# Last mixture of experts: first token groups loaded before the stage boundary, later parts judged with two banks, their ranking interleaved with tiles, one weight step

**Profiler page.** The page is one execution under the profiler, slowest core; times in us unless marked ns, Lnnn a source line. Parts: engine busy times, 40 slices in busy tenths (PEclk is TensorE's granted clock), DMA queues, the critical chain, the costliest instruction groups (busy, mean ns, idle before and its releaser), DMA issues. The chain is left out here.

```text
span 1652.2 us, 32544 instructions
## 1 busy us (share of the span) xinstructions
PE 1404.0 (85%) x10212; PEld 1307.7 (79%) x10212; DVE 937.6 (57%) x2531; ACT 797.2 (48%) x2316; POOL 527.7 (32%) x708
## 2 busy tenths in 40 slices
PE   3799999999996899975799998989966968678990
PEld 2799989999996899964599997979945945477980
DVE  7655466888545434543655556443437894366662
ACT  4211124444336877764444445466646643356540
POOL 2300007777424355542000000413340003255745
PEclk7899999999998899996899999989967999799995
DMA  6200000111301544310000000013313400123542
GB/s 229 64 1 1 1 8 23 27 27 27 119 22 60 170 126 115 103 54 18 0 1 1 1 1 1 30 50 102 88 29 62 114 26 20 44 85 104 142 129 73
DMA packets 102527, 95.01 MB, mean 58 GB/s; under 512 B 12616, under 2 KB 94164, under 8 KB 100960
## 3 DMA queue, kind: packets, MB, share of 16 engines
q1 hardware_dynamic: 90080, 64.27, 12.9%
q0 software_dynamic: 12288, 28.73, 6.5%
HBM read 46.42 MB, written 36.70 MB: 50 GB/s over the span
## 5 line engine op out<-in xcount | busy, mean ns | idle before, releaser
L1313 POOL DMA_INDIRECT slots<-U,m_slot_at x180 | 175.4, 974 | 374.3 <-DVE m_slot_at L1238 206.7
L1049 PE MATMUL m_pre<-m_xg,m_own 128*128 128x128 f32 x1888 | 257.8, 281 | 24.9 <-DVE m_h L1275 14.7
L1049 PEld LDWEIGHTS m_pre<-m_xg,m_own 128*128 128x128 f32 x1888 | 236.9, 197 | 29.0 <-issue 26.4
L1141 ACT ACTIVATE m_h<-m_pre,m_own 128x128 f32<-128x128 f32 x572 | 164.0, 373 | 60.4 <-PE m_pre L1049 60.2
L1669 PE MATMUL at_mixed<-at_v,at_probs 128*128 128x130 f32 x1296 | 178.1, 276 | 3.1 <-DVE at_normed L1767 2.3
L1669 PEld LDWEIGHTS at_mixed<-at_v,at_probs 128*128 128x128 f32 x1296 | 173.6, 192 | 7.8 <-ACT at_probs L1731 3.6
L1731 ACT ACTIVATE at_probs<-at_scores 128x384 f32<-128x384 f32 x216 | 105.4, 491 | 145.5 <-PE at_scores L1685 144.0
L1744 DVE TENSOR_REDUCE at_peaks<-at_sampled 128x1 f32<-128x512 f32 (+1 forms) x180 | 113.0, 636 | 57.9 <-PE at_sampled L1652 57.5
L1322 POOL DMA_INDIRECT U<-results,m_slot_at x108 | 103.7, 960 | 120.6 <-DMA results<-m_y 53.0
L1061 PE MATMUL m_out<-out_a,m_h 128*128 x744 | 100.4, 279 | 0.4 <-issue 0.3
L697 ACT ACTIVATE l_probs<-l_scores 126x384 f32<-126x384 f32 x96 | 47.2, 491 | 104.2 <-PE l_scores L576 104.2
(11 more groups left out here) (408 smaller groups left out, 3475.7 us busy)
## 6 DMA issues: line engine op xcount, KB each, us to landing
m_x_in<-slots SPq DMA_DIRECT2D x62, 256.0 KB, 3.6
results<-m_y SPq DMA_DIRECT2D x62, 256.0 KB, 2.5
slots<-zeros SPq DMA_DIRECT2D x3, 2048.0 KB, 15.7
l_queries<-l_parts SPq DMA_DIRECT2D x256, 18.0 KB, 1.8
slots<-U,m_slot_at POOLq DMA_INDIRECT x180, 2.2
dc_down_high<-dc_split POOLq DMA_DIRECT2D x8, 312.0 KB, 5.4
dc_down_low<-dc_split POOLq DMA_DIRECT2D x8, 312.0 KB, 9.0
X<-in_x SPq DMA_DIRECT2D x4, 576.0 KB, 5.4
```

The source lines that it names most:

```text
L1049: last = pe.matmul(pre[n % 2][:, c * 128:(c + 1) * 128], own[n % RING][:, c * 128:(c + 1) * 128], xg[n % RING][:, :], start=True, stop=True)
L1141: last = act.activation(h[n % HELD][:, c * 128:(c + 1) * 128], pre[n % 2][:, c * 128:(c + 1) * 128], act_func, bias=own[n % RING][:, HID + ...
L1313: pool.indirect_dma_start(slots[b], bass.IndirectOffsetOnAxis(ap=slot_at[b][k][:, n:n + 1], axis=0), tokens[b][:, n, :], None).then_inc(la ...
```

**Timings so far.**

- median of 3 runs: 1650.34 us (1649.76 to 1650.55)
- time of the profiled execution: 1654.21 us
- its span in the trace: 1652.2 us
- busy, share of the span: PE 85%, DVE 57%, ACT 48%, POOL 32%
- mean granted clock of PE: 0.926
- `m7` stage after the boundary: from 1424.7 us to the end

**Task.**

```python
x = x + conv_3(_ln_c(x), ...)              # the layer before, called the woven stage here
t = _to_tokens(x)
# L3_ffn on _ln_t(t):
router_logits = x @ router_w
probs = softmax(router_logits)
routing_weights, selected_experts = top_k(probs, 2)
routing_weights = routing_weights / routing_weights.sum(axis=-1, keepdims=True)
combine = zeros((T, E)).at[arange(T)[:, None], selected_experts].add(routing_weights)
h = silu(x @ w1[e]) * (x @ w3[e]) * combine[:, e]
out = sum over e of h @ w2[e]
x = _from_tokens(t + out, x)
```

**Patch.** The changed kernel differs in five places.

1. SP issues the first two loads of `m_x_in` of `m7` inside the woven stage (`early_groups=2`). The two buffers are allocated in space that is free there.
2. The planned distance of a send in the woven stage goes from 1.3 to 1.0, which places 24 rather than 22 of part 0's sends there.
3. Parts that aren't led (parts 1 and 2 of `m7`) are judged with two banks.
4. The planned start of part 2's judging goes from 26 to 20 behind that of part 1, and the exponentials of the weights from `END + 14` to `END + 34`.
5. The chains on DVE of parts that aren't led yield after every two instructions (`pause`), so that expert tiles can be ordered between them. This also acts on part 2 of `m1`; `m3` has no such part.

```diff
-    def __init__(self, judge_at, parts, rank_at, banks, end, sends_from, send_at, send_gap, weigh_after=0.0):
+    def __init__(self, judge_at, parts, rank_at, banks, end, sends_from, send_at, send_gap, weigh_after=0.0, early_groups=0, between_parts=26.0):
...
-        return lead.judge_at(b, t) if b < led else from_end + 26.0 * (b - led) + t
+        return lead.judge_at(b, t) if b < led else from_end + between_parts * (b - led) + t
...
-                if n >= turned_banks:
-                    pe.wait_ge(rows_copied, n - turned_banks + 1)
+                held_banks = 2 if b >= led else turned_banks
+                if n >= held_banks:
+                    pe.wait_ge(rows_copied, n - held_banks + 1)
...
             link = Chain(dve, step[b])
+            beside, at = b >= max(led, 1), 0.0
+
+            def pause(gap):
+                nonlocal at
+                if beside:
+                    at += gap
+                    yield at
+
...
+            at = judged_at[b] + 1.0
             dve.wait_ge(measured[b], 1)
             stat = stats[b]
             link(dve.tensor_tensor(total[b][:, :], stat[:, :, 1], stat[:, :, 4], ALU.add))
             link(dve.tensor_tensor(apart[b][:, :], stat[:, :, 1], stat[:, :, 4], ALU.subtract))
+            yield from pause(0.24)
...
+                yield from pause(0.4)
                 link(dve.tensor_reduce(peak[b][k][:, :], source[:, :, :], AX.X, ALU.max))
                 link(dve.tensor_tensor(near[b][:, :, :], source[:, :, :], per_token(peak[b][k][:, :]), ALU.is_equal))
+                yield from pause(0.4)
...
             for k in range(top):
+                yield from pause(0.7)
                 link(dve.tensor_tensor(near[b][:, :, :], place[b][:, :, :], pick[b][k][:, :, :], ALU.mult))
                 link(dve.tensor_reduce(slot[b][k][:, :], near[b][:, :, :], AX.X, ALU.add))
+                yield from pause(0.7)
                 last = dve.tensor_copy(slot_at[b][k][:, :], slot[b][k][:, :])
...
             for i in range(groups[b]):
-                yield expert_at[b] + max((i - 2) * G, i * 0.1 - 2) * COST
+                if b == 0 and i < early_groups:
+                    yield lead.end - 0.5 + 0.1 * i
+                else:
+                    yield expert_at[b] + max((i - 2) * G, i * 0.1 - 2) * COST
...
-        lead = Lead(lambda b, t: PLAN["judge"][t], 1, (PLAN["rank"],), 1, END, 0, PLAN["send"], 1.3, weigh_after=END + 14.0)
+        lead = Lead(lambda b, t: PLAN["judge"][t], 1, (PLAN["rank"],), 1, END, 0, PLAN["send"], 1.0, weigh_after=END + 34.0, early_groups=2, between_parts=20.0)
...
+            room_of(ahead, "above_in_3", FILTERS + OUT - taken)
+            seventh.x_in.extend(ahead.enter_context(nc.sbuf_tensor(f"m7_x_in{u}", [128, GROUP, C], F32)) for u in range(2))
```

More of the change, by code:

```diff
@@ L878, in mixture @@
     led = lead.parts if lead else 0
+    early_groups = lead.early_groups if lead else 0
+    between_parts = lead.between_parts if lead else 26.0
     turned_banks = lead.banks if lead else 2
@@ L1203, in part @@
             yield judged_at[b] + 4.5
+            at = judged_at[b] + 4.5
             raw = rows[b][:, :, C:JUDGED]
@@ L1227, in part @@
             yield rank_at[b] + 1.0
+            at = rank_at[b] + 1.0
             dve.wait_ge(ranked[b], 1)
@@ L1241, in part @@
             yield rank_at[b] + 6.0
+            at = rank_at[b] + 6.0
             link(dve.scalar_tensor_tensor(ends[b][:, :], starts[b][:, :], 1.0 / 128, tiles_of[b][:, :], ALU.mult, ALU.add))
             link(dve.tensor_tensor(past[b][:, :, :], every(ends[b][0:1, :], groups[b] * G), along(P("tile_number", rows=1, width=groups[b] * G), E), ALU.is_le))
+            yield from pause(0.5)
             link(dve.tensor_reduce(passed[b][:, :], past[b][:, :, :], AX.X, ALU.add))
@@ L1481, in finish @@
                 allocate(b, lambda n, shape, dt=F32: s.ctx.enter_context(nc.sbuf_tensor(n, shape, dt)))
-            x_in[:] = [s.sb(f"x_in{u}", [128, G, C]) for u in range(XIN)]
+            x_in.extend(s.sb(f"x_in{u}", [128, G, C]) for u in range(len(x_in), XIN))
             xg[:] = [s.sb(f"xg{u}", [128, 128]) for u in range(RING)]
@@ L1518, in _ @@
                         sp.wait_ge(delivered, 16 * NT)
-    return Mixture(allocate, banks, engines, finish, rows_copied, slots_ready)
+    return Mixture(allocate, banks, engines, finish, rows_copied, slots_ready, x_in)
 def attention(nc, P, XN, X, follow):
```

4 lines of the change are left out of this document (3 added, 1 removed).

**Estimate beforehand.** PE was taken as the bound, losing some 40 us at the last stage's start to waits and half clock. Terms 5.3 + 0.8 + 6.9 + 1.7 + 1.3 = 16.0 us off the median 1650.34 gave 1634.3 us, range 1630.5 to 1642.

**After the run.** Faster: a run takes 0.55% less time than it did.

| | median | lowest to highest | runs |
|---|---|---|---|
| before | 1650.34 us | 1649.76 to 1654.98 | 5 |
| changed | 1641.98 us | 1640.31 to 1644.27 | 5 |

The ratio is 0.9945, with a 95% interval from 0.9929 to 0.9961. The kernel became 8.4 us faster. 16.0 us were predicted, and the time lies 0.02 us inside the upper edge of the range (1642). The profiled execution of the changed kernel took 1641.29 us, with a span of 1639.5.

The account below looks back on a forecast made before the run.

Parts of the forecast that it names:

- A: Start of the last stage, up to pre 0: early loads and two banks remove PE's wait for the load, 5.3 us.
- clock: Pre 0 and pre 1: without the hole at the boundary PE reaches full clock earlier, 0.8 us, bounds 0 and 2.
- B: Pre 0 to pre 14: part 1's divided chains and moved exponentials shorten waits, 6.9 us, bounds 1.8 and 9.4.
- C: Part 2's judging: two banks remove waits for the copy, 1.7 us, bounds 1.2 and 2.
- D: Part 2's chains, from pre 20 on: waits for h fall from 8.0 to 6.8 us, 1.3 us gained, bounds -1 and 3.
- The counting waits for `picked`, 0.8: Term of D: in part 2 PE's counting waits 0.8 us for the picks from DVE.
- The nine weight instructions put 0.7 in its place: Term of D: on DVE the slot chain's 1.3 us goes, and the nine weight instructions cost 0.7 instead.
- The waits only move: Rival on B and D: ACT's work and the counting's wait keep h's pace; 9.6 us gained, 1640.7 us; chance 0.20.
- The early loads hold the boundary: Rival at the woven stage's end: added sends wait, the boundary moves, 6.1 us lost, 1640.4 us; chance 0.07.
- Part 1's sends become what PE waits for: Rival on part 1's sends: they start later, 4 us of reserve remain, kernel may become slower; chance 0.03.
- `m1`, put at nothing: Part 2 of m1, where DVE's chains are divided too: no gain expected, bounds -0.5 and 0.5.

Follow-up runs that it names:

- before_third: The kernel before, unchanged, profiled a third time: 1650.26 us.
- only_loads: Kernel before plus only the early loads and the send distance of 1.0; one bank, undivided chains, old planned times: 1651.13 us, ratio 0.9994.
- banks_plan: no_pauses without the early loads, so two banks and both new planned times, 22 sends in the woven stage: 1649.0 us, ratio 0.9984.
- no_pauses: The changed kernel with DVE's chains undivided, all else of the change kept: 1642.1 us, ratio 0.9946.
- loads_banks: only_loads plus two banks for judging; no pauses, old planned times of part 2 and of the exponentials: 1644.29 us, ratio 0.9948.
- weights_early: no_pauses with the exponentials of the weights back at their old planned time, END + 14: 1641.92 us, ratio 0.9947.
- before_again: The kernel before, unchanged, profiled a second time: 1655.41 us beside 1652.18, ratio 1.0023.

**Why the prediction was right, and where it was wrong.**

The gain was forecast as 16.0 us and measured as 8.4, and the time is inside the range by 0.02 us, while the five executions lie from 1640.31 to 1644.27. That it lies inside is luck. Right were the direction and step A; the sum was too large for the reasons below.

The table has each step by its marks, against both bases. Judging of part 2 costs 4.5 us over the floor there (tiles 16 to 18 take 3.71, 3.01 and 2.15) and 3.5 in the changed kernel (tiles 12 to 14: 3.11, 2.53, 2.21).

| step | predicted | against the predicting profile | against before_third |
|---|---|---|---|
| A, to pre 0 | 5.3 | 6.8 | 6.4 |
| clock, in pre 0 and pre 1 | 0.8 | part of B | part of B |
| B, pre 0 to pre 14 without judging | 6.9 | 33.6 - (29.8 - 3.5) = 7.3 | 4.4 |
| C, judging of part 2 | 1.7 | 1.0 | 1.0 |
| D, pre 14 to pre 32 without judging | 1.3 | -2.0 | -2.0 |
| sum | 16.0 | 13.1 (end mark 12.8) | 9.8 (end mark 9.6) |

- **A was right.** Two tiles back to back, sends and loads hidden. Pre 0 came 5.62 us behind the first judged tile, 7.07 in the sum: the first two tiles took 2.85 us where the sum had 3.40, and the last judged tile ran at full clock. That `only_loads` and `banks_plan` gain so little shows that it needs both.
- **The clock term was counted twice.** Its 0.8 us lie in pre 0 and pre 1, and B starts from all 33.6 us between pre 0 and pre 14, which hold these two already. Pre 0 to pre 2 takes 2.12 us in the changed kernel, 3.34 in the predicting profile, and 2.12 in `before_third`: against that base there was nothing to gain.
- **B's number was right against its own base**: pre 14 was 29.8 behind pre 0, predicted 29.3. Pre 4 waits 1.01 (1.2 predicted), the counting 1.06 (2.5), behind a wait of 0.83 for h 3 at its out, with half clock behind it as foreseen. POOL sends part 1 from 1452.39 (1454).
- **But B's gain doesn't come from the divided chains**, through which the prediction's walk reached it. In `no_pauses`, with the chains in one piece, pre 14 is 29.5 behind pre 0. In `loads_banks`, with the old planned times, it is 30.7 as in `before_third`; in `weights_early`, which differs from it only in the planned start of part 2, it is 30.5 with part 2's judging already in it. Tiles 12 to 14 take 4.2 us over the floor in `before_third` without any judging (the wait of 2.33 us and the half clock behind it), and 3.5 in the changed kernel with the judging in them. So most of the 4.4 us is judging placed where PE would otherwise wait, and 1.0 is the late exponentials.
- **The failed step is in the last line of the working**: "the profiled execution took 1654.21, 3.9 above the median", and the sum was set against the median. Of these 3.9 us, 2.9 were half clock between pre 0 and pre 14 (the time by which `before_third` is shorter there). B counted them as part of its gain, and the subtraction took them off a second time. `before_again` and `before_third` show the same waits without that loss. The 3.9 fell on the prediction in full, and the changed kernel's own profile was 0.7 below its median: 4.6 of the 7.7 us between prediction and median. The other 3.1 are the sum's, 16.0 for 12.9 between the two profiled executions.
- **D failed in sign**, 3.3 us. Two terms were too small. "The counting waits for `picked`, 0.8": it waits 1.80 us, and with half clock behind it and a wait of 0.90 for `m_y` ahead of it tiles 20 and 21 take 5.27 and 2.76. That is 5.1 over the floor, where the prediction had this 0.8, 1.2 for the exponentials and 2.1 for U. "The nine weight instructions put 0.7 in its place": DVE's timeline of the changed kernel shows them in front of the last `slot_at` and h 23:

```profile
1482.36 0.25 DVE L1264 TENSOR_REDUCE m_slot<-m_near 128x12 f32<-128x96 f32 x1
1482.64 0.17 DVE L1164 TENSOR_SCALAR m_summed<-m_behind 128x12 f32<-128x12 f32 x1
...
1484.46 0.17 DVE L1169 TENSOR_TENSOR m_weight<-m_behind,m_weight 128x12 f32<-128x12 f32 x1
1484.67 0.17 DVE L1266 CAST m_slot_at<-m_slot 128x12 int32<-128x12 f32 x1
...
1485.29 0.41 DVE L1308 TENSOR_TENSOR m_h<-m_gated,m_pre 128x256 f32<-128x256 f32 x1
```

  They hold DVE for 2.0 us, and pre 25 waits 1.86. Tiles 25 to 27 are 3.8 us over the floor, where the prediction had 0.7 for the weights and 0.4 for the codes; this is the larger part of the 3.3. `weights_early`, without them there, has the stretch from pre 14 to pre 32 1.5 us shorter than `no_pauses`.
- **C was smaller**: 1.0 us, below its bounds of 1.2 to 2 (0.5 from the banks alone in `loads_banks`).
- **Rivals.** *The waits only move* gave 1640.7, nearer than the forecast, and it is true of D: a chain's wait became one of the counting. Against `before_third` B and D together are 2.4 us, where the forecast had 8.2 and this rival 1.8; and `no_pauses` shows that dividing the chains brought no time on balance. For the chains as a whole the rival was nearer right than the forecast, though B by itself is above the 1.8 that it gave. *The early loads hold the boundary* did not happen. *Part 1's sends become what PE waits for* did not happen either, but the margin that the prediction saw is gone. The timeline of PE's weight loads in the changed kernel has this row at the first tile of part 1:

```profile
1493.96 0.14 PEld L1045 LDWEIGHTS m_x_turned<-params_sb,m_x_in 128*128 128x128 f32 x1 [0.65 <-DMA m_x_in<-slots]
```

  In `no_pauses` this wait is 1.64 us, in `weights_early` 1.72. The group's load is moved from 1490.32 on, not from the 1486.7 of the prediction, directly behind a store of results on SP's queue; the sends are done some 5 us before. In the kernel before, the load of 1501.41 had PE's transpose behind it at 1505.07, and the median load there needs 3.3 us from issue to landing. So the 5 us of margin that the prediction gave were not there before the change either. `m1`, put at nothing, was at nothing: from its first judged tile to its last pre it takes 198.7 us in the kernel before and in the changed one.
- **Open:** why PE's waits at tiles 55 to 62 of `m7` differ between executions of one kernel (pre 48 to pre 62 from 22.8 to 27.1 us) was not tried.

**What to carry to other kernels.**

Before a sum of waits in one profile is set against the median, look at a second and third profile of the same kernel. An excess over the median can lie in the very stretch that the change removes, and then it must not be taken off twice. When a chain is divided to let tiles pass, its consumer on the other engine must move by as much; otherwise the wait can come back there, here with half clock behind it. And where two terms of a sum are read from one stretch, see that none of its time stands in both. Last, test parts that remove neighbouring waits together as well as apart: 1.0 and 2.6 us apart were 8.9 together.

**What the runs showed of the hardware.**

The granted clock behind the same wait can differ between executions of one kernel. Behind a wait of 2.27 us for the same h, the kernel before went on with pre of 1.34 and 1.67 us in one profile, with 1.13 and 1.06 in two others; `banks_plan` had 1.96 behind its wait of 2.27. It doesn't always: behind the wait of 2.33 ahead of pre 12 all three profiles of the kernel before went on at 1.91 to 1.92, and in both counting waits of the changed kernel, of only 1.06 and 1.80 us, the next pre took 1.92. So what half clock costs behind a wait can't be read from one profile. Behind the wait of 2.27 it was 0 or 1.6 us, and a range has to hold both. What decides it no run here shows.

A table load is 1.28 us, and the next instruction follows without a gap. ACT's timeline of the changed kernel, at silu's table behind part 2's root and at the exponentials' table:

```profile
1465.39 1.28 ACT L1141 ACT_TABLE_LOAD   x1
1466.69 0.38 ACT L1141 ACTIVATE m_gated<-m_pre 128x256 f32<-128x256 f32 x1
...
1473.63 1.28 ACT L1092 ACT_TABLE_LOAD   x1
1474.93 0.42 ACT L1092 ACTIVATE m_behind<-m_behind 128x12 f32<-128x12 f32 x3
```

From start to start it is 1.30 us in both places. The Trainium skill (ScalarE: Activation LUTs, What ACT_TABLE_LOAD costs) adds 1380 ns of drain to a load of 1283 ns; this trace agrees on the load and shows no drain in either place.
